# A delta-rule block and two local-attention layers on 8 cores: the last pair's chain recast, and the orders of work of the last stage changed

**Profiler page.** One profiled execution on the slowest core, in us unless ns is written; L12 is line 12 of the kernel. 1 busy time (PEld: TensorE's weight loads), 2 busy tenths in 40 slices (PEclk: granted clock), 3 DMA queues, 4 the chain that ended last, 5 costly groups with the idle time before them and its releaser, 6 DMA issues. The chain is left out here.

```text
span 455.4 us, 15065 instructions; the slowest of 8 cores (451.2 to 455.4 us)
## 1 busy us (share of the span) xinstructions
PE 391.5 (86%) x6473; PEld 292.0 (64%) x6473; DVE 284.2 (62%) x590; ACT 172.1 (38%) x362; POOL 154.1 (34%) x217
## 2 busy tenths in 40 slices
PE   2769899798898998898898899999998878888776
PEld 1347778678587677587587576664745665565554
DVE  3357676877776676867867765245498125794243
ACT  3524234243343243342342122112424762438623
POOL 1338483874373274463652642001021000120010
PEclk9778999999999799999998999999999979999999
DMA  6883000000000000000000000000002000020000
GB/s 168 230 245 112 4 3 3 4 3 3 3 4 3 1 4 3 4 3 3 3 4 4 1 4 2 2 0 1 0 1 47 1 2 0 0 49 1 1 0 17
DMA packets 8725, 10.74 MB, mean 24 GB/s; under 512 B 1194, under 2 KB 6740, under 8 KB 8660
## 3 DMA queue, kind: packets, MB, share of 16 engines
q1 hardware_dynamic: 8660, 9.79, 8.0%
HBM read 8.53 MB, written 0.20 MB: 19 GB/s over the span
## 5 line engine op out<-in xcount | busy, mean ns | idle before, releaser
L457 PE MATMUL b_wk<-b_td,b_em 64*64 64x64 f32 x1280 | 48.5, 226 | 2.3 <-DVE b_em L881 2.0
L722 ACT ACTIVATE b_ysb<-b_wk 128x512 f32<-128x512 f32 x40 | 23.9, 597 | 69.7 <-PE b_wk L457 69.5
L457 PEld LDWEIGHTS b_wk<-b_td,b_em 64*64 64x64 f32 x1280 | 43.2, 139 | 5.6 <-DVE b_em L881 4.4
L1132 POOL TENSOR_TENSOR b_mt<-b_mt,b_em 128x192 f32<-128x192 f32 x48 | 39.1, 814 | 14.6 <-DVE b_em L881 14.5
L718 ACT ACTIVATE b_us<-b_cu 64x128 f32<-64x128 f32 x64 | 17.3, 270 | 68.8 <-PE b_cu L400 68.4
L442 PE MATMUL b_lv<-b_kq,b_kr 64*64 64x64 f32 x1536 | 36.6, 227 | 4.1 <-issue 1.9
L881 DVE TENSOR_TENSOR b_em<-b_lv,w_masks 128x512 f32<-128x512 f32 x48 | 32.6, 680 | 11.3 <-PE b_lv L442 10.9
L474 PE MATMUL b_wk<-b_ysb,b_tT 64*64 64x64 f32 x1024 | 38.2, 221 | 0.2 <-ACT b_ysb L722 0.2
L1146 POOL TENSOR_TENSOR b_kr<-b_kr,b_tot 128x256 f32<-128x256 f32 x40 | 26.9, 673 | 30.5 <-PE b_lv L442 30.5
L1862 POOL TENSOR_TENSOR d_qx<-d_qx,d_qc 128x512 f32<-128x512 f32 x6 | 7.6, 1270 | 84.5 <-DVE d_qx L1731 84.5
L442 PEld LDWEIGHTS b_lv<-b_kq,b_kr 64*64 64x64 f32 x1536 | 30.0, 136 | 9.1 <-DVE b_kq L896 4.9
(11 more groups left out here) (252 smaller groups left out, 885.9 us busy)
## 6 DMA issues: line engine op xcount, KB each, us to landing
w_wqkv<-in_wqkv_dram SPq DMA_DIRECT2D x2, 768.0 KB
d_vs<-d_vs SPq DMA_DIRECT2D x8, 130.0 KB, 2.3
w_ff<-in_ff_w_dram SPq DMA_DIRECT2D x3, 256.0 KB, 4.9
w_w<-in_w_dram SPq DMA_DIRECT2D x2, 341.0 KB
w_wv<-in_v_w_dram SPq DMA_DIRECT2D x1, 512.0 KB, 6.4
w_wo<-in_out_w_dram SPq DMA_DIRECT2D x1, 512.0 KB, 10.5
w_awo<-in_wo_dram SPq DMA_DIRECT2D x2, 256.0 KB
w_wqka<-in_k_w_dram SPq DMA_DIRECT2D x1, 448.0 KB, 7.3
```

What stands on the lines that cost most here:

```text
L457: mm = nc.tensor.matmul(wk[r, h, cols(c)], em[r, e_slot(l, h), cols(c)], td[b % 2][r, h, cols(c)], start=True, stop=True)
L722: nc.scalar.activation(ysb[:, :, :], wk[:, :, 0:TC], ACT.Copy).then_inc(y_copy.sem, 1)
L1132: nc.gpsimd.tensor_tensor(v, v, halves(em, (e_slot(l, 0) + 1) * TC + Q, n, True, TC - Q, [2 * TC, 2]), ALU.add).then_inc(mt_up.sem, 1)
```

**Timings so far.**

| What | Value |
|---|---|
| Median of 3 runs | 454.99 us (454.54 to 459.34) |
| Profiled execution, its own time | 457.25 us |
| Span of the profiled execution, slowest of 8 cores | 455.4 us (cores: 451.2 to 455.4) |
| TensorE busy | 391.5 us (86% of the span) |
| VectorE busy | 284.2 us (62%) |
| ScalarE busy | 172.1 us (38%) |
| GpSimd busy | 154.1 us (34%) |
| TensorE / VectorE busy, 270 to 300 us (last pair's chain) | 29.26 / 11.61 us of 30 |
| TensorE / VectorE / ScalarE busy, 332 to 391 us (first layer of stage d) | 51.20 / 32.04 / 30.97 us of 59 |
| Mean granted TensorE clock, by core | 0.964 to 0.975 |

**Computes.**

```python
def step(s, inp):
    qt, kt, vt, at, bt = inp
    s = s * at[..., None]
    u = jnp.einsum('bhd,bhdv->bhv', kt, s)
    s = s + bt[..., None, None] * (kt[..., None] * (vt - u)[..., None, :])
    out = jnp.einsum('bhdv,bhd->bhv', s, qt)
    return (s, out)
```

```python
def _layer(x, wqkv, qs, ksc, wo, lg, lb, w1, b1, w2, b2):
    h = shift_token(x)
    q, k, v = jnp.split(h @ wqkv, 3, axis=-1)
    ...
    q = l2norm(q) * qs
    k = l2norm(k) * ksc
    q, k = rotary_xpos(q, k)
    o = local_attention(q, k, v)   # 8 heads, windows of 64 with the window before
    x = x + o @ wo
    h = shift_token(x)
    ...                            # layer norm
    a, g = jnp.split(h @ w1 + b1, 2, axis=-1)
    x = x + (a * gelu(g)) @ w2 + b2
    return x
```

**Change tried.**

**Last pair (stage b).** For the last pair, T is applied to values and decayed keys of all blocks at once, into `sqb`. From this, for each block, a matrix A (a diagonal of decays minus a product of keys) and a product B are made, so the state goes from block to block as S' = A S + B: a product with A added in PSUM to B, and a copy. The subtraction from the values, the product with T and the copy of its result are done for each block beside that. The turning of the pair's keys is done during the last step of the loop. The filler products between the blocks are left out. Adding the last but one pair's output, and two of the gate's sums, come later. Two GpSimd operations are added in the last step of the loop.

```diff
+            def turn_last_keys():
+                pe.wait_ge(kq_up.sem, kq_up.at(0, LP))
+                pe.wait_ge(lvl_done.sem, lvl_done.at(0, LP))
+                for c in range(NC):
+                    for q in range(2):
+                        at = c * 2 * C + 3 * q * Q
+                        mm = nc.tensor.matmul(lv[block_rows(q), 0, tile(c)], kq[LP % 3][:, at:at + Q], ident[:, :], start=True, stop=True)
+                mm.then_inc(scan_mm, 1)
...
+            def last_times(g):
+                for c in (2 * g, 2 * g + 1):
+                    for h, q in ((0, 0), (1, 1), (1, 0), (0, 1)):
+                        r, at = block_rows(q), c * 2 * C + h * C
+                        mm = nc.tensor.matmul(lv[r, g, at - g * 512:at - g * 512 + C], tT[LP % 2][r, h, cols(c)], pair[r, at:at + C],
+                                              start=True, stop=True)
+                mm.then_inc(scan_mm, 1)
+            def last_shifts(g):
+                for c in (2 * g, 2 * g + 1):
+                    for h, q in ((0, 0), (1, 1), (1, 0), (0, 1)):
+                        if 2 * c + q in (0, NS - 1):
+                            continue
+                        r, at = block_rows(q), (c % 2) * 2 * C + h * C + Q
+                        mm = nc.tensor.matmul((wk, xo)[g][rows(h), q, cols(c)], sqb[r, g, at:at + Q], keys_t[r, c, rows(h)],
+                                              start=True, stop=True)
+                mm.then_inc(scan_mm, 1)
+            def last_base(s):
+                c, q = divmod(s, 2)
+                for h in range(2):
+                    r, at = block_rows(q), (c % 2) * 2 * C + h * C
+                    mm = nc.tensor.matmul(state_bank(s)[rows(h)], keys_t[r, c, rows(h)], sqb[r, c // 2, at:at + Q], start=True, stop=True)
+                mm.then_inc(base_mm, 1)
+            def last_state(s):
+                c, q = divmod(s, 2)
+                pe.wait_ge(shift_done, 1 + (1 if s == 1 else 2 if s < 4 else 3))
+                pe.wait_ge(base_mm, s + 1)
+                for h in range(2):
+                    mm = nc.tensor.matmul(state_bank(s)[rows(h)], shifts[rows(h), c, q * Q:(q + 1) * Q], states[rows(h), cols(s)],
+                                          start=False, stop=True, skip_group_check=True)
+                mm.then_inc(su_mm.sem, 1)
+            def last_read(s):
+                q = s % 2
+                for h in range(2):
+                    at = s * C + q * Q
+                    mm = nc.tensor.matmul(wk[block_rows(q), h, cols(s)], kq[LP % 3][rows(h), at:at + Q], states[rows(h), cols(s)],
+                                          start=True, stop=True)
+                mm.then_inc(x_mm.sem, 1)
+            def last_query(s):
+                q = s % 2
+                for h in range(2):
+                    at = s * C + (1 - q) * Q
+                    mm = nc.tensor.matmul(xo[block_rows(1 - q), h, cols(s)], kq[LP % 3][rows(h), at:at + Q], states[rows(h), cols(s)],
+                                          start=True, stop=True)
+                mm.then_inc(query_mm, 1)
+            def last_new(s):
+                c, q = divmod(s, 2)
+                r = block_rows(q)
+                pe.wait_ge(x_done.sem, last(x_done, s - 1))
+                for h in range(2):
+                    mm = nc.tensor.matmul(lv[r, 0, c * C + h * DK:c * C + (h + 1) * DK], tT[LP % 2][r, h, cols(c)], xs[r, c * C + h * DK:c * C + (h + 1) * DK],
+                                          start=True, stop=True)
+                mm.then_inc(u_mm.sem, 1)
+            def last_add(s):
+                c, q = divmod(s, 2)
+                r, other = block_rows(q), block_rows(1 - q)
+                pe.wait_ge(u_copy.sem, last(u_copy, s - 1))
+                pe.wait_ge(query_mm, s - 1)
+                for h in range(2):
+                    mm = nc.tensor.matmul(xo[other, h, cols(s)], mt[LP % 3][r, h, cols(c)], us_all[r, c * C + h * DK:c * C + (h + 1) * DK],
+                                          start=False, stop=True, skip_group_check=True)
+                mm.then_inc(o_mm.sem, 1)
...
-            chain_u(HP, 0)
-            keep_busy(wk, 3 * Q)
-            chain_s(HP, 0)
-            keep_busy(wk, 3 * Q)
-            for s in range(1, NS):
-                chain_x(HP, s)
-                keep_busy(wk, 3 * Q)
-                chain_u(HP, s)
-                keep_busy(wk, 3 * Q)
+            spare = pj
+            pe.wait_ge(t_up.sem, t_up.at(0, LP))
+            pe.wait_ge(scan_copy, 1)
+            pe.wait_ge(values_done, 1)
+            last_times(0)
+            last_times(1)
+            pe.wait_ge(kh_copy.sem, kh_copy.at(0, LP))
+            pe.wait_ge(u_copy.sem, u_copy.at(0, LP))
+            pe.wait_ge(s_done.sem, s_done.at(0, LP))
+            pe.wait_ge(acc_done.sem, acc_done.at(0, LP - 1))
+            pe.wait_ge(scan_copy, 2)
+            last_base(0)
+            last_shifts(0)
+            last_base(1)
+            pe.wait_ge(s_done.sem, last(s_done, 1))
+            last_state(1)
+            pe.wait_ge(o_done.sem, o_done.at(0, LP))
+            pe.wait_ge(shift_done, 1)
+            last_shifts(1)
+            last_base(2)
+            pe.wait_ge(mt_up.sem, mt_up.at(0, LP))
+            for s in range(2, NS):
+                pe.wait_ge(s_done.sem, last(s_done, s))
                 if s < NS - 1:
-                    chain_s(HP, s)
+                    last_state(s)
+                if s < NS - 2:
+                    last_base(s + 1)
+                if s > 2:
+                    last_new(s - 1)
+                if s > 3:
+                    last_add(s - 2)
                 if s == 3:
-                    turn_y(HP - 1)
-                if s == 4:
-                    project(HP - 1)
-                if s >= FIRST:
-                    chain_o(HP, s)
-                if s not in (3, 4, NS - 1):
-                    keep_busy(wk, 3 * Q)
-            keep_busy(wk, T, 4)
+                    pe.wait_ge(shift_done, 4)
+                if s > 2:
+                    last_query(s - 1)
+                last_read(s)
+            turn_y(LP)
+            last_new(NS - 1)
+            last_add(NS - 2)
+            last_query(NS - 1)
+            keep_busy(spare, 2 * C)
+            last_add(NS - 1)
+            project(LP)
+            keep_busy(spare, T, 4)
             turn_y(HP)
-            keep_busy(wk, 2 * C)
+            keep_busy(spare, 2 * C)
             project(HP)
-            keep_busy(wk, T, 3)
...
+            nc.scalar.activation(sqb[:, 0, :], lv[:, 0, :], ACT.Copy).then_inc(scan_copy, 1)
+            rms(LP)
+            for s in range(2, NS):
+                c, q = divmod(s, 2)
+                if s == NS - 1:
+                    copy_yT(LP)
+                act.wait_ge(u_mm.sem, last(u_mm, s - 1))
+                nc.scalar.activation(us_all[block_rows(q), tile(c)], lv[block_rows(q), 0, tile(c)],
+                                     ACT.Copy).then_inc(u_copy.sem, 1)
...
+            def take_state(s):
+                if s == 1:
+                    dve.wait_ge(base_mm, 1)
+                else:
+                    dve.wait_ge(su_mm.sem, last(su_mm, s - 1))
+                nc.vector.tensor_copy(states[:, cols(s)], state_bank(s - 1)).then_inc(s_done.sem, 1)
+            def take_shift(bank, offset, dims, first, n):
+                nc.vector.tensor_tensor(view(shifts, first * Q, [[Q, n], [1, Q]]), view(qs, first * Q, [[Q, n], [1, Q]]),
+                                        view(bank, offset, dims), ALU.subtract).then_inc(shift_done, 1)
+            def take_rest(s):
+                c, q = divmod(s, 2)
+                dve.wait_ge(x_mm.sem, last(x_mm, s - 1))
+                nc.vector.tensor_tensor(view(xs, c * C, [[DK, 2], [1, DK]], Q, q * Q), bv[LP % 3][block_rows(q), c],
+                                        wk[block_rows(q), :, cols(s)], ALU.subtract).then_inc(x_done.sem, 1)
...
+            dve.wait_ge(scan_mm, 3)
+            nc.vector.tensor_copy(sqb[:, 1, :], lv[:, 1, :]).then_inc(shift_done, 1)
+            take_state(1)
+            dve.wait_ge(scan_mm, 4)
+            dve.wait_ge(values_done, 2)
+            take_shift(wk, 512, [[1, Q]], 1, 1)
+            take_shift(wk, Q, [[512, 2], [1, Q]], 2, 2)
+            take_state(2)
+            dve.wait_ge(scan_mm, 5)
+            take_shift(xo, 2 * Q, [[Q, 2], [512, 2], [1, Q]], 4, 4)
+            for s in range(2, NS - 1):
+                take_state(s + 1)
+                take_rest(s)
+                if s == 2:
+                    sum_y(LP)
+                if s == 4:
+                    invert_y(LP)
+            take_rest(NS - 1)
+            dve.wait_ge(gate_done, 1)
```

```diff
+                def put_mask(layer, c):
+                    mask, = weights(0, "mask")
+                    if c == 0:
+                        pe.wait_ge(v_copy.sem, at(v_copy, layer, 2))
+                    else:
+                        pe.wait_ge(qkT_copy.sem, at(qkT_copy, layer, 2 * c))
```

(151 more changed lines are left out.)

183 lines of the change are left out of this document (85 added, 98 removed).

**After the run.** Faster: a run takes 4.6% less time than it did.

The kernel took 435.73 us (median of 4 runs, 435.25 to 435.9) against 456.28 us (4 runs of the kernel before, 454.54 to 459.34): a ratio of 0.954, with a 95% interval of 0.948 to 0.960, or 20.5 us less. The profiled execution's span was 433.5 us on the slowest core (431.0 to 433.5 over the eight).

The account below looks back on a forecast made before the run. The prediction took one dependent chain to set the pace where the change acts. The last pair's 5 us and 5 us a layer in stage d make 15, less 1 for waits elsewhere: 441 us, between 435 and 448.

Parts of the forecast that it names:

- the forecast of 10 us: Stage d: masks, sorting, shifted sums and projections together were to give 5 us a layer, 10 in all.
- A block of the chain at 1.8 us: Last pair, stage b: a block falls from 2.86 to about 1.8 us, giving back 7 us over seven blocks.
- Two us for making A and B: Last pair, stage b: making A and B takes about 2 of the 7 us given back, leaving 5 us.
- Exponents 3 us earlier because the masks leave the path: Stage d: masks leave the path and small VectorE operations halve; exponents about 3 us earlier despite a later first rotation.
- Masks on the path: Stage d, each layer: masks take TensorE 1.98 us between copied keys and scores, and leave the path.
- Sorting the first tile's products, 2 us a layer: Stage d: the first tile's product with the values, sorted, takes about 1.9 us in place of 3.96.
- Shifted sums, 0.8 us gained: Stage d: the shifted sums were to lose about 0.8 us.
- 1 us a layer for doubled projections: Stage d: if the halves of the doubled projections overlap only in part, both cost 1 us more a layer.
- The rival: Halves don't overlap (8 us), exponents gain nothing, TensorE's clock falls: about 460 us; chances 0.05 within 1%, 0.02 slower.

**Why the prediction was right, and which steps and sizes were off.**

**The outcome.** The kernel is 20.5 us faster (456.28 to 435.73 us) for two causes of about equal weight. The first is the last pair's chain as S' = A S + B: from the last update of T to the gate's last sum 29.4 us became 19.1 us, and with this part alone on top of the old stages c and d the stretch also took 19.1 us. The other is stage d, 10.2 us over both layers. Of its changes two were put back one at a time and are shown: masks written while TensorE waits for the rotation, and sorting the first tile's products. The forecast was 441 us in a range of 435 to 448. The time was inside, near its low end. That stage d came out near the forecast of 10 us is in part luck: the exponents gained less than was assumed, a loss of 1 us a layer that was assumed for the projections wasn't there, and in layer 0 1.7 us are a matter of the clock.

**A block of the chain at 1.8 us: mis-sized.** The prediction gave the recast too little credit, by adding the five other products of a block at 0.3 us each. A block took 0.86 us (2.86 before), and from the first state to the last 11.8 us were saved where 7 were forecast. The other products overlap each other. Timeline of TensorE in one block, core 0 of the kernel after, first rows of four steps of the kernel with four products each:

```profile
284.65 0.32 PE L746 MATMUL b_lv<-b_al,b_tT 64*64 64x64 f32 x2
284.77 0.24 PE L757 MATMUL b_xo<-b_kr,b_mt 64*64 64x64 f32 x1
284.78 0.27 PE L736 MATMUL b_xo<-b_qk,b_kq 64*64 64x64 f32 x2
...
285.00 0.23 PE L727 MATMUL b_wk<-b_qk,b_kq 64*64 64x64 f32 x2
```

The sixteen products of these steps took 0.58 us together (284.65 to 285.23 us), where 0.3 us each would be 1.2. What sets the pace of 0.86 us is only partly known. With each state copied a second time, 0.25 us more on the carried path, the first four blocks were 0.18 us longer each, so there it is the carried path. At the end of the chain the values' side, at 1.02 us a block, is slower than the states. One filler a block made a block 0.17 us longer.

**Two us for making A and B: in another place, and smaller.** The first state was copied 3.0 us after the last update of T in either kernel. The work of A and B took the place of turning and copying the keys behind the loop, which is now done within it. But from the last state to the end of the gate's last sum the kernel now takes 11.0 us in place of 9.5, as the values' side ends later than the states: 1.5 us. So the last pair gave 10.3 us (11.8 less 1.5) where 5 were forecast, and this is the 5 us by which the time undershot the forecast.

**Exponents 3 us earlier because the masks leave the path: mis-sized, and not by the masks.** They began 1.0 us earlier in layer 0 (20.4 us after `hs` in place of 21.4) and 2.0 us earlier in layer 1 (15.7 in place of 17.7). The forecast let the first rotation begin 1 us later. In layer 0 it began 2.2 us later (3.3 us after `hs` against 1.1), since one Square now waits for queries and keys both, and in layer 1 0.15 us later. And the exponents don't wait for scores in the end. This is ScalarE's timeline on the profiled core of the kernel after; the maxima of the first tile were ready at about 336.9 us:

```profile
337.77 0.60 ACT L1832 ACTIVATE d_kT<-d_pb 128x512 f32<-128x512 f32 x1 [2.79 <-PE d_pb L1646]
338.38 1.28 ACT L1841 ACT_TABLE_LOAD   x1
339.68 2.92 ACT L1841 ACTIVATE d_ex<-d_pb,d_low,d_rn 128x128 f32<-128x128 f32 x8
```

The copy of the second tile's keys stands ahead of the exponents in ScalarE's order, and waits for a transpose. With the masks put back right ahead of the scores, and the clock full up to there, the first tile's exponents in layer 1 began 15.65 us after `hs` in place of 15.70: the same. So the masks aren't what moved them. Which of the other changes did wasn't run.

**Masks on the path: right, but what they delay is the later tiles.** With the masks put back right ahead of the scores, the attention parts of the two layers grew by 6.2 and 5.3 us. About 3.3 us of it in layer 0 are two masks that fell behind a wait (the third never left the chain): the second tile's scores came that much later. The rest there is mostly clock. In layer 1 it is 3.75 us on cores with equally many pieces at half clock. At full clock the attention part of layer 0 took 44.3 us with the old stage d (seen on three cores of the kernel with the last pair's part alone) and 41.4 with the new: 2.9 us. Sorting gives 2.0 of that and masks 3.3, so the rest of the new order, the wide Square and the later rotation above all, takes back some 2.4 us. That last figure is worked out, not run, and so is what it is put down to. In layer 1 the attention part at full clock went from 40.6 to 36.7 us, 3.9 us.

**Sorting the first tile's products, 2 us a layer: right.** With them alternating again, 32 instructions took 4.12 us in place of 2.15, and the attention part of layer 0 on a core at full clock 2.0 us more. The forecast of 1.9 us for the sorted group leaned on the last tile's 1.66 us, a row of which most ran at half clock (a granted clock of 0.65 from 374.0 to 375.6 us), so that its size was met in part by luck.

**Shifted sums, 0.8 us gained, against 1 us a layer for doubled projections: the second term wasn't there.** The 16 instructions of 64 output channels took 1.90 us where 8 of 128 took 1.94. Timeline of TensorE, core 0 of the kernel after:

```profile
357.12 1.90 PE L1733 MATMUL d_pb<-d_oT,w_awo 128*64 128x256 f32 x16
```

The halves run at the same time in two halves of the array, and the rest of a layer gained 1.4 and 0.8 us. The Trainium skill, "TensorEngine Tiling (Array Packing)", section "Key Properties", says that different tiles can load weights and multiply in parallel; the trace agrees, with twice the instructions in 1.90 us.

**The rival.** It feared that TensorE would fall to a lower clock without fillers. In the chain it fell on two of eight cores of the profile and cost them 3.4 us (22.5 against 19.1), not enough to turn the sum. In stage d the pieces at half clock went both ways. In layer 0 all eight cores of the kernel before met one or more, and three of eight of the kernel after, and 1.7 of the 4.6 us gained there (46.0 - 44.3) are of this kind. In layer 1 it was four of eight before and seven of eight after, and the median gain (3.4 us) is 0.5 us less than the one at full clock (3.9).

**What stays open.** Doubled projections unsplit, and narrow Squares with the masks ahead, weren't run, nor any other change of stage d by itself. What sets the pace at the end of the new chain isn't decided: with a second copy of each state one of the seven extra copies took 0.82 us beside a product of GpSimd, and may be over half of the 1.1 us that the stretch grew by. The 8 us (0.982) by which the last pair's part alone shortened the kernel agree within the interval with the 10.3 us of its stretch, no closer. Each kernel has one profiled execution, so counts of cores at half clock are from one execution each.

**What to carry to other kernels.**

When a recurrence runs alone at the end of a kernel, count the hand-overs between engines on its carried value and turn the step into one product that accumulates onto a prepared term: here six hand-overs at 2.86 us a block became two at 0.86. Work that depends on nothing late, such as a mask, belongs ahead of a wait in the engine's order, not behind it, and its worth is read from the idle time in front of the next instruction. To time an extra instruction on a path, look at its own duration on every repetition first: one of seven equal copies took 0.82 us in place of 0.20. Group products by the shape of array that they use, and when fillers are taken out or work gets sparser, look at the granted clock of every core, in every stage, before judging.

**What the runs showed of the hardware.**

- Two products of 64 output channels on different halves of the array cost as much as one of 128: 16 instructions of 256 columns took 1.90 us, 8 took 1.94.
- A change between 64-row and 128-row products costs: 32 instructions took 4.12 us with 15 changes and 2.15 with one, 0.14 us a change.
- In the old chain fillers cost 0.28 us in the one block compared at full clock and saved 6 us in all: without them all eight cores fell to a granted clock of 0.50. In the new chain, denser and without fillers, two of eight fell; with one filler a block none did, at a price of 1.0 us for every core.
- A copy of 128x64 elements on VectorE from one SBUF array to another took 0.20 us, and 0.74 to 0.82 us on each of eight cores where it ran beside a product of 0.83 us on GpSimd.
